# Relational stage of a four-layer graph network: one gather per edge chunk, node-major sums, bf16 picks in the setup, one register load per phase

## The diff under test

- Third stage, gathers: each of the 416 chunks is gathered once, into a ring of 40 slots; a unit reads its chunk's slot by a second register. Unit u waits for the arrival of chunk u, and units 416 to 439 wait for none.
- Third stage, sums: the 0/1 matrix is now the stationary operand and the gathered rows move, so that the sums have nodes on partitions. The bias comes in by a product with a row of ones, ahead of the self-loop product. The tail (residual, normalization, scores) then needs no turn of y, and its groups are written out one behind the other rather than in a hardware loop.
- Setup: values are split into two bf16 parts, the picks are done in bf16, and those by tile are placed amid the products of the first table. Part of the zeroing of PSUM goes from VectorE to ScalarE. Four more transposes make the columns of row numbers by chunk.
- Fourth stage: the registers of a phase's 32 units are loaded at once for the weighted sums, where there were six loads.

```diff
+RING = SG + TILES - 1
...
+            def gathers_by_chunk():
+                for c in range(CHUNKS):
+                    if c >= SG:
+                        pool.wait_ge(sum_done[1], c - SG + 1)
+                    slot = c % RING * FEAT
+                    pool.indirect_dma_start(ring[:, slot:slot + FEAT], None, typed_table,
+                                            bass.IndirectOffsetOnAxis(ap=chunk_cols[:, c:c + 1], axis=0)).then_inc(arrived[c % SG], 16)
...
-            gathers(1)
+            gathers_by_chunk()
...
+            def pick(out_ap, values, sel, lo, n):
+                for j in range(4):
+                    for part_no, value in enumerate(values):
+                        last = pe.matmul(out_ap, value(j), sel[:, j, lo:lo + n],
+                                         start=(j == 0 and part_no == 0), stop=(j == 3 and part_no == len(values) - 1))
+                return last
...
+            def picks_by_tile():
+                pe.wait_ge(picks_ready, 1)
+                pick(bank(5, TU), chunks_of(code_parts), sel7, 0, TU)
+                pick(bank(6, TU), chunks_of(val_parts), sel7, 0, TU)
+                pick(bank(7, TU, 1), numbers, sel7, 0, TU).then_inc(picked, 1)
...
                 for i in range(GROUPS):
+                    if k == 0 and i == 3:
+                        picks_by_tile()
...
+            def sum_of_chunk(u, tile_reg, slot_reg):
+                tile = pe.snap(tile_reg, min_val=0, max_val=TILES - 1)
+                slot = pe.snap(slot_reg, min_val=0, max_val=RING - 1)
+                if u < CHUNKS:
+                    pe.wait_ge(arrived[u % SG], 16 * (len(range(u % SG, TU, SG)) + u // SG + 1))
+                pe.matmul(PS[:, ds(tile * P, P)], one[:, u % SR, :], ring[:, ds(slot * FEAT, FEAT)],
+                          start=False, stop=True, skip_group_check=True).then_inc(sum_done[1], 1)
...
             for c0 in range(0, PADN, 512):
-                pe.matmul(PS[:, c0:min(c0 + 512, PADN)], selfw[:, :], xT[:, c0:min(c0 + 512, PADN)], start=True, stop=True)
+                n = min(512, PADN - c0)
+                pe.matmul(PS[:, c0:c0 + n].rearrange("p (t d) -> p t d", d=FEAT), onesf[0:1, :],
+                          L2b_bc[0:1, :].unsqueeze(1).broadcast_to([1, n // FEAT, FEAT]), start=True, stop=False, skip_group_check=True)
+            for t in range(TILES):
+                pe.matmul(PS[:, t * P:t * P + P], xT[:, t * P:t * P + P], selfw[:, :], start=False, stop=True, skip_group_check=True)
             for b in range(TU // 8):
-                pe.load(regs[0:8], tile7[0:1, 8 * b:8 * b + 8])
+                pe.load(regs[0:16], tile_slot[0:1, b, :, :].rearrange("o k n -> o (k n)"))
                 pe.wait_ge(one_ready[1], 8 * b + 8)
                 for u in range(8 * b, 8 * b + 8):
-                    sum_unit(1, u, regs[u - 8 * b])
+                    sum_of_chunk(u, regs[u - 8 * b], regs[8 + u - 8 * b])
             pe.wait_ge(sums_out, 2)
-            for i in range(1, GROUPS + 1):
-                pe.wait_ge(y_T[3], i)
-                turn_group(1, lambda i, j: u1[:, j * P:(j + 1) * P], i - 1).then_inc(y_turned[3], 1)
...
+            for i in range(GROUPS + 1):
+                if i < GROUPS:
+                    pe.wait_ge(x_ready[3], i + 1)
+                    turn_group(i % 2, node_tile, i).then_inc(x_again[3], 1)
+                if i > 0:
+                    pe.wait_ge(x_T[3], i)
...
+            def load_tiles(p):
+                if p >= 0:
+                    units = phase_units(p)
+                    pe.load(sum_regs[0:len(units)], tile7[0:1, units[0]:units[0] + len(units)])
...
-                n = len(units)
-                pe.load(regs[0:n], tile7[0:1, units[0]:units[0] + n])
                 pe.wait_ge(ones3, units[-1] + 1)
-                for u, reg in zip(units, regs):
-                    tile = pe.snap(reg, min_val=0, max_val=TILES - 1)
+                for u in units:
+                    tile = pe.snap(sum_regs[u - GP * p], min_val=0, max_val=TILES - 1)
...
             for p in range(PHASES):
                 more = p + 1 < PHASES
+                load_tiles(p - 1)
                 pe.wait_ge(operand_ready, operand_of(p, "carry_top"))
...
-            dve.memset(PS[:, :], 0.0).then_inc(banks_zero, 1)
+            dve.memset(PS[:, 2560:], 0.0).then_inc(banks_zero, 1)
...
+            act.activation(PS[:, 0:2560], PS[:, 0:2560], ACT.Copy, scale=0.0).then_inc(banks_zero, 1)
...
+            for i in range(GROUPS + 2):
+                if i < GROUPS:
+                    if i > 0:
+                        dve.wait_ge(x_ready[3], i)
+                    measure3(i)
+                if i > 1:
+                    keep_scored(i - 2)
+                if i < GROUPS:
+                    normalize3(i)
```

More of the change, by code:

```diff
@@ L156, in build @@
         i_tmp, e_cum = part(PER * 12, PER, I32, ROWS), part(PER * 13, PER, F32, ROWS)
-        sel7 = part(7168, 4 * TU, F32, ROWS).rearrange("p (j u) -> p j u", j=4)
-        sel4 = part(8928, 4 * WUP, F32, ROWS).rearrange("p (j u) -> p j u", j=4)
-        sel_ge = part(11840, 4 * WUP, F32, ROWS).rearrange("p (j u) -> p j u", j=4)
+        sel7 = part(7168, 2 * TU, BF16, ROWS).rearrange("p (j u) -> p j u", j=4)
+        sel4 = part(8928, 2 * WUP, BF16, ROWS).rearrange("p (j u) -> p j u", j=4)
+        sel_ge = part(11840, 2 * WUP, BF16, ROWS).rearrange("p (j u) -> p j u", j=4)
+        code_parts, val_parts, val4_parts, src_parts = (part(PER * q, PER, BF16, ROWS).rearrange("p (k e) -> p k e", k=2) for q in (11, 13, 7, 8))
+        chno_parts = sb("chno_parts", [ROWS, 2, 4], BF16)
         rel4, lo4, key4 = hT[:, 0:WUP], hT[:, WUP:2 * WUP], hT[:, 2 * WUP:3 * WUP]
@@ L175, in build @@
         g = part(14848, SG * FEAT).rearrange("p (s f) -> p s f", s=SG)
+        ring = part(0, RING * FEAT)
         cbuf = part(0, 13312, U16).rearrange("p (s c) -> p s c", s=2)
@@ L191, in build @@
         linked = hT[0:1, 2510:2960]
-        last1, alone = rows[0:1, 0:450], rows[0:1, 450:900]
-        rel_t = rows[0:TURN, 1000:1260].bitcast(BF16)
+        last1, alone = xn[0:1, 0:450], xn[0:1, 450:900]
+        rel_t = xn[0:TURN, 1000:1260].bitcast(BF16)
         taken = [0]
@@ L503, in _ @@
                 pool.wait_ge(s, 16 * GROUPS)
-            gathers(0)
+            gathers_by_unit()
             for s in typed_written:
                 pool.wait_ge(s, 32 * GROUPS)
-            gathers(1)
+            gathers_by_chunk()
             pool.wait_ge(gat_written, 16 * GROUPS)
@@ L656, in _ @@
             act.wait_ge(sum_done[1], TU)
[L657 to L666, removed]
+            act.activation(sums3n[:, 0:1536], PS[:, 0:1536], ACT.Relu).then_inc(sums_out, 1)
+            for i in range(GROUPS):
+                norm(3, i)
+                act.wait_ge(x_again[3], i + 1)
+                act.activation(xT[:, i * GW:i * GW + GW], region(i % 2), ACT.Copy).then_inc(x_T[3], 1)
             def weigh(p, q):
@@ L753, in unit @@
                     if k == 0:
-                        last = pe.matmul(bank(u % 5), onesb[:, :], L0b_parts[:, 512 * half:512 * half + 512], start=False, stop=True)
+                        last = pe.matmul(bank(u % 5), onesb[0:96, :], L0b_parts[:, 512 * half:512 * half + 512], start=False, stop=True)
                     last.then_inc(typed_done[k], 1)
                 for i in range(GROUPS):
+                    if k == 0 and i == 3:
+                        picks_by_tile()
                     for j in range(GROUP):
@@ L765, in _ @@
             typed(0, L0W_sb)
+            pe.wait_ge(picks_ready, 2)
+            pe.wait_ge(picks_kept, 1)
+            pe.wait_ge(typed_evac[0], 10 * GROUPS)
+            half = WUP // 2
+            for a in range(2):
+                pick(bank(a, half), chunks_of(val4_parts), sel4, a * half, half)
+            for a in range(2):
+                last = pick(bank(4 + a, half), chunks_of(src_parts, (1,)), sel4, a * half, half)
+            last.then_inc(picked, 1)
+            for a in range(2):
+                last = pick(bank(2 + a, half), chunks_of(src_parts, (0,)), sel4, a * half, half)
@@ L767, in _ @@
+            last.then_inc(picked, 1)
+            for a in range(2):
+                pick(bank(6 + a, half, 1), numbers, sel4, a * half, half)
+            for j in range(4):
+                last = pe.matmul(PS[0:1, 3584 + 310:3584 + 310 + WINS], onesb[0:ROWS, 0:1], sel_ge[:, j, 0:WINS], start=(j == 0), stop=(j == 3))
+            last.then_inc(rows_picked, 1)
             pe.wait_ge(loaded_w, 16 * 27)
-            pe.wait_ge(typed_evac[0], 10 * GROUPS)
+            pe.wait_ge(picks_kept, 2)
@@ L769, in _ @@
+            pe.wait_ge(low_kept, 1)
+            for j in range(4):
+                pe.transpose(bank(4, CHUNKS)[:, ROWS * j:ROWS * j + ROWS], f_code[:, P * j:P * j + P], identf[0:ROWS, 0:ROWS])
             for n in range(12):
                 pe.transpose(PS[:, n * P:(n + 1) * P], wraw[:, n, :], identf[:, :])
```

(104 more changed lines are left out.)

96 lines of the change are left out of this document (54 added, 42 removed).

## The computation

```python
edge_index = jnp.stack([src, dst])          # 3125 nodes x 128, 53125 edges sorted by dst, 8 edge types
x = ln(x + L0(x, edge_index, edge_type))    # gated: sum of typed messages, then a GRU
x = ln(x + L1(x, edge_index))               # two mean convolutions with linear layers
x = ln(x + L2(x, edge_index, edge_type))    # relational (the "third stage")
x = ln(x + L3(x, edge_index))               # attention with 4 heads

def L2(x, weight, self_loop_weight, bias, edge_index, edge_type):
    hr = jnp.einsum('nd,rdo->rno', x, weight)
    msg = hr[edge_type, src]
    agg = jax.ops.segment_sum(msg, dst, num_segments=3125)
    return relu(agg + x @ self_loop_weight + bias)
```

## Where the time went without the edit

| | |
|---|---|
| time, median of 3 runs | 2495.04 us (2491.03 to 2497.47) |
| the profiled execution: time, span | 2496.38 us, 2494.5 us |
| TensorE (PE) busy | 1797.5 us, 72% |
| GpSimd (POOL) busy | 1276.2 us, 51% |
| VectorE (DVE) busy | 1187.8 us, 48% |
| ScalarE (ACT) busy | 816.3 us, 33% |
| indirect gathers of stages one and three | 880, mean 951 ns |
| granted TensorE clock, mean | 0.664 |

### One profiled run, no edit

One profiled execution on the slowest core, in us unless ns is written; L12 is line 12 of the kernel. 1 busy time (PEld: TensorE's weight loads), 2 busy tenths in 40 slices (PEclk: granted clock), 3 DMA queues, 4 the chain that ended last, 5 costly groups with the idle time before them and its releaser, 6 DMA issues.

```text
span 2494.5 us, 30835 instructions
## 1 busy us (share of the span) xinstructions
PE 1797.5 (72%) x6492; PEld 1193.1 (48%) x6492; DVE 1187.8 (48%) x4900; ACT 816.3 (33%) x2587; POOL 1276.2 (51%) x1347
## 2 busy tenths in 40 slices
PE   7777776766679989997666666664237888887884
PEld 3334444444344444444344343333127777777784
DVE  4299988887263333320111111114245555656555
ACT  4144333333143223332000000000025666656765
POOL 1267777777400000004777777772577777766400
PEclk9888678788589999987555555555555555555555
DMA  7223333333402313214222222221332322322100
GB/s 230 76 89 99 90 100 89 95 95 94 151 0 82 137 69 158 111 79 174 53 53 53 52 53 53 52 53 34 97 88 72 88 72 71 82 67 66 35 1 26
DMA packets 77229, 201.84 MB, mean 81 GB/s; under 512 B 28114, under 2 KB 38411, under 8 KB 73748
## 3 DMA queue, kind: packets, MB, share of 16 engines
q0 software_dynamic: 42528, 87.58, 14.6%
q1 hardware_dynamic: 24532, 89.77, 9.6%
q10 hardware_dynamic: 10016, 22.65, 2.5%
HBM read 149.41 MB, written 50.49 MB: 80 GB/s over the span
## 4 chain that ended last, share of the span: by engine, by line
PE 44%; DVE 21%; DMA 13%; POOL 8%; issue 7%; ACT 7%; SPq 0%; DVEq 0%; ACTq 0%; POOLq 0%
DMA big<-typed_table,code_cols 12%; PE PS L912 10%; PE PS L999 9%; POOL big L498 5%; DVE big L1263 5%; PE PS L819 5%; ACT big L677 5%; PE PS L751 4%; DVE big L1261 3%; DVE big L1262 3%; PE PS L1000 3%; POOL big L513 2%; PE PS L812 2%; DVE big L1269 2%; PE PS L724 2%
## 5 line engine op out<-in xcount | busy, mean ns | idle before, releaser
L498 POOL DMA_INDIRECT big<-typed_table,code_cols x880 | 836.9, 951 | 855.7 <-DMA typed_table<-work 488.8
L819 PE MATMUL PS<-big 128*128 128x128 f32 x1760 | 545.3, 433 | 272.6 <-DMA big<-typed_table,code_cols 253.5
L819 PEld LDWEIGHTS PS<-big 128*128 128x128 f32 x1760 | 380.4, 282 | 444.9 <-issue 442.8
L513 POOL DMA_INDIRECT big<-gat_table,src_cols x440 | 429.5, 976 | 216.7 <-issue 102.7
L1269 DVE TENSOR_SCALAR big<-count_f,rel 128x128 f32<-128x128 f32 x880 | 187.2, 291 | 523.7 <-PE PS L819 523.7
L999 PE MATMUL PS<-big 128*128 128x128 f32 x880 | 342.1, 493 | 69.4 <-ACT big L677 46.5
L999 PEld LDWEIGHTS PS<-big 128*128 128x128 f32 x880 | 233.7, 326 | 89.7 <-issue 89.5
L812 PE MATMUL PS<-big 128*128 128x416 bf16 x611 | 197.3, 443 | 108.0 <-DVE big L1263 73.5
L1263 DVE TENSOR_SCALAR big<-count_h,hT 128x400 bf16<-128x400 f16 x611 | 226.6, 371 | 0.0
L564 ACT ACTIVATE big<-PS 128x416 uint16<-128x416 f32 x196 | 101.4, 517 | 318.2 <-PE PS L812 293.5
L677 ACT ACTIVATE big<-big,xT 128x32 f32<-128x32 f32 x896 | 192.4, 307 | 0.0
(11 more groups left out here) (357 smaller groups left out, 1910.6 us busy)
## 6 DMA issues: line engine op xcount, KB each, us to landing
big<-counts SPq DMA_DIRECT2D x12, 3328.0 KB, 10.4
typed_table<-work SPq DMA_DIRECT2D x50, 512.0 KB, 2.6
counts<-big ACTq DMA_DIRECT2D x49, 416.0 KB, 2.6
buf<-rel_rows SPq DMA_DIRECT2D x14, 1040.0 KB, 5.9
big<-typed_table,code_cols POOLq DMA_INDIRECT x880
big<-gat_table,src_cols POOLq DMA_INDIRECT x440
gat_table<-rows SPq DMA_DIRECT2D x5, 330.0 KB, 3.1
out_dram<-rows SPq DMA_DIRECT2D x4, 320.0 KB
```

What stands on the lines that cost most here:

```text
L498: pool.indirect_dma_start(g[:, u % SG, :], None, typed_table, bass.IndirectOffsetOnAxis(ap=code_cols[:, u:u + 1], axis=0)).then_inc(arrive ...
L513: pool.indirect_dma_start(gg[:, u % GR, :], None, gat_table, bass.IndirectOffsetOnAxis(ap=src_cols[:, u:u + 1], axis=0)).then_inc(arrived[ ...
L819: pe.matmul(PS[:, ds(tile * P, P)], g[:, b, :], one[:, u % SR, :], start=False, stop=True, skip_group_check=True).then_inc(sum_done[k], 1)
```

## Forecast, written ahead of the run

The prediction saw a chain of stages with different limits: gathers on GpSimd pace the first and third, TensorE, ScalarE and VectorE alternate in the fourth. 28 + 13 + 17 + 17 = 75 us off 2495 gives 2420 us, between 2390 and 2450.

## Timing with the edit

Faster: a run takes 3.0% less time than it did.

The kernel after takes 2418.2 us (median of 4 runs, 2417.24 to 2420.39); run beside it, the kernel before took 2494.5 us (4 runs, 2491.03 to 2497.47). The ratio is 0.9696, 95% interval 0.9679 to 0.9713: faster by 3%, 76 us.

The account below looks back on a forecast made before the run.

Parts of the forecast that it names:

- Setup and first stage: Setup and first stage: bf16 picks amid the products let counting begin near 98 us, moving the stage forward about 28 us.
- the forecast's 82: Setup: with the bf16 picks amid the products, the first table is done some 6 us later, near 82 us.
- Gathers of the third stage: Third stage: 24 fewer gathers save 30 us, about 24 units left after the last arrival give 17 back; net 13.
- Tail of the third stage: Third stage's tail: VectorE sets the pace, about 6 us a group, some 38 us instead of 55.6; 17 saved.
- Fourth stage: Fourth stage: fewer register loads holding TensorE gain two groups a phase, 1.2 us for each of 14 phases, about 17.
- The strongest way to the other side: Dense stage, 750 to 1150 us: TensorE's clock falls to 0.75, costing over 90 us, time 2510; chance of slower 0.03.

## Looking back

### Why the forecast total held and where its terms did not

The kernel became faster by 76 us (2494.5 to 2418.2, ratio 0.9696, interval 0.9679 to 0.9713), against a forecast of 75. The main cause is not one thing but four, of about the same size, one in each part of the chain that was changed; in the two traces they sum to 79.1 us: the setup and first stage 18.7, the gathers of the third stage 20.2, its tail 18.0 and the fourth stage 19.8, with 2.5 in the second stage, which the change doesn't touch. Two of the forecast's terms were off by 7 to 9 us, in opposite directions, and the tail's came out by another path than the one given. That the errors nearly cancel, so that the sum came out so well, is luck.

- **Setup and first stage, forecast 28, measured 18.7: the step that failed most.** The mechanism was right. The first gather starts at 84.98 instead of 99.59 us, and GpSimd no longer stands still for 11.35 us, because the first sums begin before its 16 buffers are full (97.38 instead of 130.29). It isn't the bf16 type alone that does it: in the kernel before 20.2 us of picks stood ahead of the first gather, and 12.5 of them, picks for the counting, now come behind those by tile, which take 4.7 us in bf16. What was missed: the first gather came 3 us after the forecast's 82. The forecast let the table land at 75.4 us in the kernel before, but there the issue of its last part ends; by the trace that part landed 3.0 us after its issue began, near 78.1. In the kernel after it was issued at 79.43 and landed 4.6 us later, near 84.0, and the gather waited for it. With the picks moved behind the products of the table the first gather started at 80.19. And the pace of the gathers was taken to be fixed at 1.25 us, but eight of the first ones took 1.5 to 1.8 us instead of 0.94; why is open. From first to last the gathers needed 558.6 us, where before they needed 551.3 without the standstill; 7.3 us were lost in a stage that the forecast merely shifted.
- **Gathers of the third stage, forecast 13, measured 20.2.** 24 gathers less gave the forecast 30 us (the last one starts 50.8 us earlier, of which 21.2 were there at the stage's start). The price was mis-sized: 24 units whose rows are long there remain after the last arrival, put at 0.7 us each, 17 us back. They took 0.37 us each, 8.8 us in all. The 0.79 us from which the 0.7 was estimated was the time of a sum that stands alone and waits for its rows, at a granted clock of 0.50 (1.2 GHz); in a closed run at that clock a unit takes 0.43 us. The rest is the clock, which rose to 1.0 (2.4 GHz) within the run, at 1662.1 us: the last eight units took 0.28 us each. An estimate from these rows for the run at 0.50 throughout is 10.7 us (24 times 0.43 and a reload of 0.37). With 440 gathers put back and all else left, the stage from its first gather to its last sum took 20.1 us longer, so that fewer gathers are the cause and the turned sums by themselves gave nothing there.
- **Tail of the third stage, forecast 17, measured 18.0: right in size, by another path.** The tail takes 37.6 us instead of 55.6 (forecast 38), and a group 6.25 (forecast about 6). But the forecast had VectorE alone set that pace, with its sum, statistics, kept rows and normalization one behind the other. VectorE works 5.0 us of a group and stands 1.25 waiting for TensorE's scores. The path goes from the normalization (1.4 us) over the turn (1.3) and the scores (2.3) on TensorE to the kept rows (1.2), and the sum and statistics (2.4) run beside it; that both ways come to about 6 us is luck. With the overlap of the groups taken away the tail took 43.2 us: 5.6 of the 18.0 are the overlap, with a share that may be the clock's (on average 0.63 against 0.53 without the overlap), 12.4 the rest, with no turn of y, SBUF as source and a loop written out, which were not parted.
- **Fourth stage, forecast 17, measured 19.8.** The forecast had 1.2 us for each of 14 phases. It is about 1.8 for each of 11, and nothing in the first three: two waits of TensorE fall away in each phase, 1.56 us named a wait for issue and 1.16 named a wait for ScalarE, and one load of 1.42 comes in at the top of the phase. The path grows by only 1.10 us there. From a phase's first products over the two waits for ScalarE that stayed to the next phase's first products the gains are 1.53, 1.39 and -1.10, together 1.82. With the loads by group put back alone, the kernel took 2437.6 us, 19.4 more, a phase 45.3 us again, and both waits were back, the second with ScalarE's name on it: that name was wrong, as the register load is an instruction that is not counted as busy, and the trace puts the wait down to the last semaphore that it sees.
- **The strongest way to the other side did not occur.** It was that TensorE's granted clock falls in the dense second stage, 2510 us. In three stretches of 100 us from 800 on, the clock was 0.98, 0.93 and 0.93, before 0.98, 0.93 and 0.96, and from 1200 us on it was 0.50 in both, but for some us around the tail of the third stage. The second stage even ended 2.5 us sooner relative to its start; no run was made for that.

### What to carry to other kernels

Price the work left over after the last arrival by what it takes back to back at the clock of the stage (0.43 us here), not by the rows in which each piece waits (0.79). A wait that the profile puts down to an engine, right ahead of a product addressed by a register, may be the load of that register: compare it with the same wait where no load stands, and load once, ahead of the chain. In a tail that several engines share, follow a group from engine to engine before you name one that sets the pace. And where the first gather needs both a table from DRAM and the picks, put the picks behind the table's last products, where they run while its last part is still landing (2.9 us after its issue), and not amid those products: that was worth 4.8 us here.

### What was not expected of the hardware

A gather issued on GpSimd can be held up while VectorE runs one compare behind the other: 0.86 us over four compares, and once 17.66 us. The timeline of the kernel after, both engines, at the first slow gather:

```profile
95.83 0.30 DVE L1318 TENSOR_SCALAR big<-count_h,hT 128x400 bf16<-128x400 f16 x1
95.83 1.80 POOL L508 DMA_INDIRECT big<-typed_table,code_cols  x1 [0.30 <-issue]
96.06 0.86 DVE L1324 TENSOR_SCALAR big<-count_f,rel 128x128 f32<-128x128 f32 x4
96.84 0.24 DVE L1316 TENSOR_SCALAR big<-laneb,hT 128x128 bf16<-128x128 bf16 x1
...
97.93 0.94 POOL L508 DMA_INDIRECT big<-typed_table,code_cols  x1 [0.30 <-issue]
```

The gather starts together with a compare that is followed by four fp32 compares in 0.86 us, and takes 1.80 us: its usual 0.94 and those 0.86. All eight slow gathers, 8.4 us apart from 95.83 us on, start this way; the last of them takes 1.52 us, the others 1.80, and these end 0.71 us after the last of the four while VectorE goes straight on with the next compare (its first pause comes at 155.75 us). The kernel before has none. With the fp32 compares spread among the others, one gather that started 0.01 us after a counting compare took 18.60 us; VectorE's first pause came 17.90 us after that start, and the gather ended 0.70 us behind it.

The Trainium skill, "SBUF — State Buffer", section "SBUF: two separate sides", has a mechanism for such a wait: a DMA issued from GpSimd has its descriptors written by GpSimd, and while VectorE runs an operation in a 2-port mode the shared ports are locked and GpSimd can't write them. The traces here agree with that in so far as GpSimd is the one that waits and all waits but the last of the eight end 0.70 to 0.71 us ahead of the gather's end, behind a run of VectorE's compares; no run shows in which mode the compares ran. By the same section one side has the pair "for the whole instruction"; here no VectorE instruction during the long hold takes over 0.31 us, yet the holds were 0.86 and 17.66 us (18.60 less 0.94), so they lasted over runs of instructions.

What stays open is when a gather is caught. The step of the two engines doesn't decide it: some 49 other gathers of the kernel after have the four fp32 compares begin about 0.23 us into them, like the eight, and take 0.94 us all the same. Nor does an unbroken run of VectorE: with the picks behind the table VectorE worked without a pause from 94.5 to 257.3 us, 17 gathers in that stretch started in the same step, together with a counting compare, and each took 0.94 or 0.95. The first of them, with the four compares:

```profile
111.35 0.94 POOL L508 DMA_INDIRECT big<-typed_table,code_cols  x1 [0.30 <-issue]
111.59 0.86 DVE L1324 TENSOR_SCALAR big<-count_f,rel 128x128 f32<-128x128 f32 x4
```

These 17 come every 8.78 us, the eight that were held every 8.40. Of six kernels, the one after and the five made from it, three had eight slow gathers in their profiled execution (itself, the one with the loads by group and the one without the overlap of the tail), one had the single long one, and two had none; of these two, the one with 440 gathers in the third stage differs in nothing that runs in the first. Its other three executions took 7.2, 7.8 and 19.5 us longer than the profiled one, which suggests that one and the same program has slow gathers in some executions and none in others; they left no trace, so this isn't shown.
